# Layer norms of a four-layer network: the centred input made by a matmul with identity minus 1/128, squared from PSUM

### What is the reference?

```python
def _layernorm(x, axis=-1, eps=1e-05):
    m = jnp.mean(x, axis=axis, keepdims=True)
    v = jnp.var(x, axis=axis, keepdims=True)
    return (x - m) / jnp.sqrt(v + eps)

x = L0_attn_hidden_states
x = x + _L0_attn_ref(_layernorm(x, axis=-1), ...)
x = x + _L0_ffn_ref(_layernorm(x, axis=-1), ...)
...
x = x + _L3_ffn_ref(_layernorm(x, axis=-1), ...)
return x
```

### What was edited?

The eight plain norms get a stage function of their own. Two constants, the identity minus 1/128 and a 128 x 32 block of 1/128, are made once by GpSimd in the load stage. In a norm TensorE multiplies each chunk by the first constant, which gives the centred chunk in PSUM; ScalarE squares it from PSUM, and after the square VectorE copies it from PSUM to SBUF. TensorE's order becomes chunks 0 to 4, the first variance, chunks 5 to 7, the first spread, the second variance, the second spread. The first spread takes banks 5, 6, 7 and 2, and the second one 0, 1, 3 and 4. The norm over 256 values keeps the old function, without the arguments it does not use.

```diff
 load_stage, gpsimd:
+                pool.memset(g.mean[:, :], 1.0 / P).then_inc(ready, 1)
+                pool.memset(over[:, :], 1.0 / P).then_inc(ready, 1)
                 pool.wait_ge(const_in, 16)
                 pool.tensor_copy(g.ident_b[:, :], g.ident[:, :]).then_inc(ready, 1)
-                pool.wait_ge(ready, 3)
+                pool.wait_ge(ready, 5)
+                pool.tensor_tensor(g.centre[:, :], g.ident[:, :], over[:, :], ALU.subtract).then_inc(ready, 1)
+                pool.wait_ge(ready, 6)
...
+def norm_stage(nc, g, name, ahead=()):
...
+        centre_ps, var_ps = [bank(i) for i in range(3)], [bank(3), bank(4)]
+        spread = [[bank(i) for i in (5, 6, 7, 2)], [bank(i) for i in (0, 1, 3, 4)]]
...
+                def centre(c):
+                    if c >= 3:
+                        pe.wait_ge(copied, c - 2)
+                    pe.matmul(centre_ps[c % 3], g.centre[:, :], g.xT[:, cols(c)], start=True, stop=True).then_inc(centred, 1)
+
+                def variance(m):
+                    pe.wait_ge(squared, 4 * (m + 1))
+                    for q in range(4):
+                        mm = pe.matmul(var_ps[m][group(q), :], g.mean[:, :], sq[:, cols(4 * m + q)], start=True, stop=True)
+                    mm.then_inc(var_ready, 1)
+
+                def broadcast(m):
+                    pe.wait_ge(inv_done, m + 1)
+                    pe.wait_ge(copied, (6, NCH)[m])
+                    if m == 1:
+                        pe.wait_ge(log_done, 2)
...
+                for c in range(5):
+                    centre(c)
+                variance(0)
+                for c in range(5, NCH):
+                    centre(c)
+                broadcast(0)
+                variance(1)
+                broadcast(1)
...
+                for c in range(NCH):
+                    dve.wait_ge(squared, c + 1)
+                    dve.tensor_copy(g.xn[:, cols(c)], centre_ps[c % 3]).then_inc(copied, 1)
+                dve.wait_ge(copied, NCH)
+                scale(0)
+                scale(1)
...
+                def square(c):
+                    act.wait_ge(centred, c + 1)
+                    act.activation(sq[:, cols(c)], centre_ps[c % 3], ACT.Square).then_inc(squared, 1)
...
+                for c in range(5):
+                    square(c)
+                inverse_root(0)
+                for c in range(5, NCH):
+                    square(c)
+                inverse_root(1)
```

More of the change, by code:

```diff
@@ L95, in load_stage @@
     with Stage(nc, "load") as s:
-        xin = s.sb("xin", [P, NT, P])
+        xin, over = s.sb("xin", [P, NT, P]), s.sb("over", [P, P])
         ps = s.ps("ps", [P, NCH, CH])
@@ L135, in _, with scale, inverse_root @@
                 dve.wait_ge(copied, NCH)
-def norm_stage(nc, g, name, src=None, dst=None, ahead=(), gain=None):
-    src, dst = src or [g.xT[:, :]], dst or [g.xn[:, :]]
-    k = len(src)
+def norm_stage(nc, g, name, ahead=()):
+    with Stage(nc, name) as s:
+        sq = s.sb("sq", [P, TOK])
+        log, inv, warm = s.sb("log", [P, 2, CH]), s.sb("inv", [P, 2, CH]), s.sb("warm", [P, 1])
+        ps = s.ps("ps", [P, 8, CH])
+        bank = lambda i: ps[:, i, :]
+        centre_ps, var_ps = [bank(i) for i in range(3)], [bank(3), bank(4)]
+        spread = [[bank(i) for i in (5, 6, 7, 2)], [bank(i) for i in (0, 1, 3, 4)]]
+        centred, copied, squared = s.sem("centred"), s.sem("copied"), s.sem("squared")
+        var_ready, log_done, inv_done, inv_spread, scaled, table = (
+            s.sem(x) for x in ("var_ready", "log_done", "inv_done", "inv_spread", "scaled", "table"))
+        cols = lambda c: slice(c * CH, (c + 1) * CH)
+        group = lambda q: slice(32 * q, 32 * q + 32)
+        with nc.Block() as block:
+            @block.sync
+            def _(sp):
+                for weights in ahead:
+                    weights.load(sp)
+            @block.tensor
+            def _(pe):
+                def centre(c):
[12 more added lines that the diff above has]
+                        pe.wait_ge(log_done, 2)
+                    for q in range(4):
+                        mm = pe.matmul(spread[m][q], g.ident[group(q), 32 * q:32 * q + 1].to_broadcast([32, P]),
+                                       inv[group(q), m, :], start=True, stop=True)
+                    mm.then_inc(inv_spread, 1)
+                for c in range(5):
[6 more added lines that the diff above has]
+                broadcast(1)
+            @block.vector
+            def _(dve):
+                def scale(m):
+                    dve.wait_ge(inv_spread, m + 1)
+                    for q in range(4):
+                        x = g.xn[:, cols(4 * m + q)]
+                        dve.tensor_tensor(x, x, spread[m][q], ALU.mult).then_inc(scaled, 1)
+                for c in range(NCH):
[4 more added lines that the diff above has]
+                scale(1)
+                dve.wait_ge(scaled, NCH)
+            @block.scalar
+            def _(act):
+                def square(c):
+                    act.wait_ge(centred, c + 1)
+                    act.activation(sq[:, cols(c)], centre_ps[c % 3], ACT.Square).then_inc(squared, 1)
+                def inverse_root(m):
+                    act.wait_ge(var_ready, m + 1)
+                    act.activation(log[:, m, :], var_ps[m], ACT.Ln, bias=g.eps[:, :]).then_inc(log_done, 1)
+                    act.wait_ge(log_done, m + 1)
+                    act.activation(inv[:, m, :], log[:, m, :], ACT.Exp, scale=-0.5).then_inc(inv_done, 1)
+                act.preload_act_table_set("natural_log_exp_and_others")
+                act.activation(warm[:, :], g.eps[:, :], ACT.Ln).then_inc(table, 1)
+                for c in range(5):
[4 more added lines that the diff above has]
+                inverse_root(1)
@@ L144, in norm_stage, with pair_norm_stage @@
+def pair_norm_stage(nc, g, name, tiles, gain):
+    src = dst = tiles
+    k = len(tiles)
     with Stage(nc, name) as s:
@@ L157, in norm_stage @@
         with nc.Block() as block:
[L158 to L161, removed]
             @block.gpsimd
@@ L211, in scale @@
                             x = dst[i][:, cols(4 * m + q)]
[L212 to L216, removed]
+                            dve.scalar_tensor_tensor(out=x, in0=x, scalar=gain.tiles["lg"][:, i:i + 1],
+                                                     in1=spread[m][q], op0=ALU.mult, op1=ALU.mult).then_inc(scaled, 1)
                 for c in range(NCH):
@@ L222, in _ @@
                 dve.wait_ge(centred, k * NCH)
-                if gain is not None:
-                    dve.wait_ge(gain.here, gain.all)
+                dve.wait_ge(gain.here, gain.all)
                 scale(0)
@@ L2704, in build @@
         g.ones, g.eps = buffer("ones", [P, P]), buffer("eps", [P, 1])
+        g.centre, g.mean = buffer("centre", [P, P]), buffer("mean", [P, 32])
         def weights(layer, stage, at, *items):
@@ L2783, in build @@
             tiles = [xs[:, 0, :], xs[:, 1, :]]
-            norm_stage(nc, g, "m3n", tiles, tiles, gain=out3)
+            pair_norm_stage(nc, g, "m3n", tiles, out3)
             ssm_out_stage(nc, g, "m3o", out3, xs, gate)
```

### What did one profiled run look like?

One profiled execution on the slowest core, in us unless ns is written; L12 is line 12 of the kernel. 1 busy time (PEld: TensorE's weight loads), 2 busy tenths in 40 slices (PEclk: granted clock), 3 DMA queues, 4 the chain that ended last, 5 costly groups with the idle time before them and its releaser, 6 DMA issues. The chain is left out here.

```text
span 3163.0 us, 43653 instructions
## 1 busy us (share of the span) xinstructions
PE 2625.5 (83%) x15621; PEld 968.3 (31%) x15621; DVE 2361.1 (75%) x2857; ACT 1894.3 (60%) x3264; POOL 1453.6 (46%) x2030
## 2 busy tenths in 40 slices
PE   7799999996588589999999429678777786998776
PEld 3122222222256322222222218223222332333222
DVE  6899999985255499999997622679999975446578
ACT  3599999994132379999999105655555541115443
POOL 4666666640654466666662047047777740000000
PEclk9699999998888789999999659879999998999898
DMA  4111111116233301111111321200000000000000
GB/s 123 45 26 28 27 29 26 29 36 119 49 94 101 110 19 26 27 30 27 26 29 40 95 70 35 88 28 21 7 7 14 7 1 0 0 0 12 0 1 27
DMA packets 160320, 117.14 MB, mean 37 GB/s; under 512 B 65301, under 2 KB 138901, under 8 KB 159856
## 3 DMA queue, kind: packets, MB, share of 16 engines
q1 hardware_dynamic: 123312, 75.29, 9.4%
q0 software_dynamic: 36800, 39.15, 4.6%
HBM read 64.26 MB, written 45.67 MB: 35 GB/s over the span
## 5 line engine op out<-in xcount | busy, mean ns | idle before, releaser
L774 DVE TENSOR_REDUCE a_att_mx<-a_att_s 128x2 f32<-128x1024 f32 x960 | 1119.2, 1218 | 90.1 <-PE a_att_s L649 87.9
L753 ACT ACTIVATE a_att_pt<-a_att_st 128x512 f32<-128x512 f32 x2048 | 1085.1, 604 | 74.2 <-PE a_att_st L678 58.8
L678 PE MATMUL a_att_st<-a_qst,a_kst 50*128 50x512 bf16 x2048 | 650.5, 386 | 5.4 <-ACT a_att_pt L753 2.0
L649 PE MATMUL a_att_s<-a_kst,a_qst 48*128 48x512 bf16 x2048 | 585.3, 396 | 61.5 <-PEq L312 32.0
L665 PE MATMUL a_att_av<-a_att_pt,a_att_vst 128*32 128x256 f32 (+1 forms) x7168 | 629.4, 423 | 8.4
L2341 POOL TENSOR_TENSOR g_xn<-m2s_hs,m2s_cb 128x1024 f32<-128x1024 f32 x128 | 300.9, 2357 | 119.0 <-DVE m2s_hs L2308 65.5
L678 PEld LDWEIGHTS a_att_st<-a_qst,a_kst 50*128 50x128 bf16 x2048 | 152.4, 94 | 547.3 <-ACT a_att_pt L753 455.7
L2308 DVE TENSOR_TENSOR_SCAN m2s_hs<-m2s_da,m2s_bps 128x1024 f32<-128x1024 f32 x128 | 292.7, 2287 | 4.4
L530 POOL TENSOR_TENSOR g_area<-g_area 128x512 f32<-128x512 f32 (+3 forms) x256 | 177.8, 695 | 144.2 <-ACT g_area L744 129.1
L665 PEld LDWEIGHTS a_att_av<-a_att_pt,a_att_vst 128*32 128x32 f32 x7168 | 143.3, 108 | 328.7 <-ACT a_att_pt L753 199.2
L2224 PE MATMUL m2s_yps<-g_xn,g_ident 128*128 128x512 f32 x512 | 243.0, 597 | 0.9
(11 more groups left out here) (474 smaller groups left out, 3883.1 us busy)
## 6 DMA issues: line engine op xcount, KB each, us to landing
a_qst<-a_qstk POOLq DMA_DIRECT2D x124, 64.0 KB, 2.3
a_kst<-a_kstk POOLq DMA_DIRECT2D x124, 64.0 KB, 2.4
f_xs<-f_sent SPq DMA_DIRECT2D x20, 396.0 KB, 3.9
a_qstk<-a_qkv_part SPq DMA_DIRECT2D x16, 384.0 KB, 3.4
f_sent<-f0r_zero SPq DMA_DIRECT2D x1, 5148.0 KB, 21.6
a_kstk<-a_qkv_part SPq DMA_DIRECT2D x32, 128.0 KB
a_kstk<-a_qkv_part SPq DMA_DIRECT2D x16, 256.0 KB
g_xn<-a_att_oev SPq DMA_DIRECT2D x256, 16.0 KB
```

The source lines that it names most:

```text
L649: mm = pe.matmul(s1[:, cut % 2, h, :], qst[u][64 * h:64 * h + SPECIAL, qt * P:(qt + 1) * P], kst[u][64 * h:64 * h + SPECIAL, kh * CH:(kh + ...
L678: pe.matmul(st[:, e % 3, :], kst[u][64 * h:64 * h + STACK, kt * P:(kt + 1) * P], qst[u][64 * h:64 * h + STACK, half * CH:(half + 1) * CH], ...
L753: act.activation(pt[:, e % 16, :], st[:, e % 3, :], ACT.Exp, scale=scale).then_inc(exp_done, 1)
L774: dve.tensor_reduce(mx[:, par, 2 * cut:2 * cut + 2], s1[:, cut % 2, :, :], AX.X, ALU.max).then_inc(s1_used, 1)
```

### How fast was the old version?

| | us |
|---|---|
| median of three runs | 3194.35 (3192.10 to 3198.84) |
| the profiled execution, its own time | 3164.65 |
| its span in the trace | 3163.0 |
| TensorE busy | 2625.5 (83%) |
| VectorE busy | 2361.1 (75%) |
| ScalarE busy | 1894.3 (60%) |
| GpSimd busy | 1453.6 (46%) |

### Did it help?

About level: a run takes 0.20% less time than it did.

The changed kernel takes 3188.81 us (median of 17 runs, 3178.90 to 3191.89) against 3193.92 us of the kernel before (17 runs, 3187.30 to 3198.84): a ratio of 0.9980, 95% interval 0.9973 to 0.9988, 4 to 9 us less. The gain is small, and its interval excludes no change.

A forecast was written before the change was run, and what follows sets the result against it. Each plain norm's own chain was taken to bound its stage: second variance near 10.05 us, then a tail of 6.22. Gains of 0 to 2 us over eight stages of 3194 gave no change, 3192.5 us, within 3184 to 3200.

The forecast's parts named there:

- The memset's 0.26 us: Start of each plain norm: the change removes the 0.26 us in which TensorE waits for the memset of its weights.
- VectorE's copy is as dear as the subtraction, and comes after the square: Centring in each norm: VectorE copies each chunk at about 0.69 us, like the subtraction it replaces, only after ScalarE's square.
- Three banks at 2.6 us per three chunks: Centring through three PSUM banks: square 0.63, copy 0.69, matmul and hand-overs about 1.2 us, just TensorE's pace of three matmuls.
- The first spread at 8.9 us, after the copy of the sixth chunk: Middle of each norm: the first spread waits for the sixth chunk's copy, 8.9 us into the stage, against 8.6 before.
- the first variance 0.8 us earlier than before: First half of each norm: with squares straight from PSUM, the first variance comes about 0.8 us earlier.
- The second variance at 10.05 us, as before: Late in each norm: after the centrings and first spread in TensorE's order, it starts near 10.05 us, against 10.03 before.
- The spread of 1.14 us: TensorE, between the first spread's start and the second variance: the spread takes 1.14 us.
- the tail of 6.22 us: End of each norm: from the second variance's start to the end of the last scaling, 6.22 us, unchanged.
- the 0.2 to 0.3 us that "may survive" per stage: Each norm as a whole: gains of 0.2 to 0.3 us may remain, over eight stages 0 to 2 us of 3194.
- The way I named for a larger gain: Each norm: first Ln and Exp finish early, copies never hold the first spread; about 1 us a stage, 3186 us.

### Why the forecast of no change came out 0.1% too slow

**Main cause.** Where TensorE works at the full clock, a norm is 0.45 us shorter, 16.25 to 15.80 us from its table load to its last scaling, which for eight would be 3.6 us. With all norms run five times in both kernels, the changed one was 24.8 us shorter over 40 norms, 0.62 us each, so the norms carry the gain. That eight times 0.62 makes 5.0 us, beside the 5.1 measured, is in part luck, as more of the repeated norms ran at the low clock.

The larger part of the 0.45 is the square taken straight from PSUM: the last square no longer waits for a subtraction of 0.69 us, so the second variance (TensorE's matmuls over the squares of the last four chunks) no longer waits 0.29 us for it. With squares taken from VectorE's copy again the norm took 16.66 us and the kernel 3199.00 us, 2.0 us more than before and within the noise: without that part there was no gain. The memset that TensorE no longer waits for is the smaller part, and its worth depends on the rest. Hoisted alone in the kernel before, it brought the norm to 16.00 us, 0.25 less; put back into the changed kernel, it cost 0.08 us, and 0.37 of the 0.45 stayed. So the two do not simply add.

**The memset's 0.26 us.** I counted it as removed, and that held (first matmul at 0.04 us). It is not a fixed price, though: put back into the changed kernel it cost 0.08 us, as the first square there begins only when ScalarE is through its table load, at 1.4 us with the memset and without it. On that load the Trainium skill ("ScalarE: Activation LUTs", *What ACT_TABLE_LOAD costs*) gives about 1283 ns, and the trace's rows agree with 1.28 us.

**VectorE's copy is as dear as the subtraction, and comes after the square.** That held, at 0.69 us and at 0.60 for the square. That the copy has to follow the square is the program's own wait; the Trainium skill ("PSUM — Partial Sum Buffer", *PSUM bank collisions raise a hardware error*) says that ScalarE and VectorE must not read one bank at once. No run here let them.

**Three banks at 2.6 us per three chunks.** I reckoned that square, copy and hand-overs empty three banks as fast as TensorE fills them. It nearly held: with six chunks ahead of the first variance, as before, TensorE took 5.56 us for them instead of 5.42.

**The first spread at 8.9 us, after the copy of the sixth chunk.** This step failed. The spread, which carries the inverse roots of the first four chunks to all partitions, started at 8.51 us. The copy ended before that, by the trace of the last norm at 3077.09, 8.37 us into the stage, about 0.5 us earlier than I had put it; what held the spread was TensorE's own queue, whose last centring ended at 3077.23. I had put the first variance 0.8 us earlier than before, at 4.8 us, and it started at 4.68. The forecast does not split the rest of the 8.9. One part shows in the traces: the Ln came 1.13 us after the start of the first variance (3073.40 to 3074.53), and in the kernel before 1.37, when ScalarE was still at the square of the sixth chunk:

```profile
3046.95 1.07 PE L180 MATMUL n_ps<-n_sq,n_mean_w 128*32 128x512 f32 x8
...
3047.78 0.63 ACT L234 ACTIVATE n_sq<-g_xn 128x512 f32<-128x512 f32 x1 [0.23 <-DVE g_xn L221]
...
3048.32 0.67 ACT L238 ACTIVATE n_log<-n_ps,g_eps 128x512 f32<-128x512 f32 x1
```

That square now stands behind the Ln, and so did not delay it.

**The second variance at 10.05 us, as before.** It follows from the step before and failed with it: 9.58 us. The spread of 1.14 us was right, and the tail of 6.22 us too. These terms add up to 16.27 us and so to no gain over 16.25; the 0.2 to 0.3 us that "may survive" per stage had no term behind them, and eight times that is 1.6 to 2.4 us, not 0 to 2. They became 0.45 us a norm, 3.6 us at the full clock. The range from 3184 to 3200 us held the measured 3188.81, but it is three times as wide as the gain and could not tell these steps apart.

**The way I named for a larger gain**, that copies never hold the first spread, is what happened. I priced it at 1 us a norm; it gave less than half of that, because the eight centrings and the first variance follow one another on TensorE up to 8.5 us. Even with TensorE free earlier, the spread could not have started before the copy of the sixth chunk ended at 8.37 us. With six and two chunks instead of five and three around the first variance the norm ended only 0.07 us earlier.

**What stays open.** The kernel's time also goes together with the granted clock of TensorE, and the forecast left that out. With the memset put back the norms were 0.08 us longer, yet the kernel took 3183.40 us, 9.5 below the kernel before, at a mean clock of 0.9185 against 0.9147. Of the 5.1 us of the change 3.6 are what the norms give at the full clock. The other 1.5 may go with the clock, inside the norms and out, but for the changed kernel that is not shown, as the clock of the kernel before in its set is not on record. In the two profiled executions the sums of the eight norms differ by 6.7 us, 3.9 of them in two norms of before that met a low clock. Whether the change raises the clock or the build happens to was not settled.

### What carries over to other kernels?

When an elementwise step is moved off the path to the next matmul, count the engine order that remains: the gain is the wait that ended last, not the step's duration. Here a step of 0.69 us left the path and, with the memset kept in both kernels, 0.37 us came back. Where a change is worth some tenths of a microsecond at eight places, repeat the places until the difference stands clear of the runs' spread, and read the stage in the trace beside it, because builds can differ by as much for reasons outside the change: with a memset put back, the norms were 0.08 us longer and the gain over the kernel before 9.5 us instead of 5.1.

### What did the runs show of the hardware?

- A norm that meets TensorE at the low clock costs up to 3 us more than at the full one: 18.91 against 15.88 us in one trace (the memset put back), at granted clocks of 0.77 and 1.00 over the stretch, and 18.80 against 16.25 us in the kernel before, at 0.79 and 1.00. The second norm met it in all six kernels whose norms ran once; which others did changed from trace to trace.
- The whole kernel's time follows the mean clock at about 1.5 us per 0.001 over 16 runs of one build and 1.1 over 19 runs of the same build in another set, and mean clocks of builds that differ by one memset in a norm lay 0.0018 apart (0.9167 and 0.9185, from two sets).
- The stage between the second and the third norm took 275 us in one profiled execution and 307 to 314 us in seven others, these with 25 to 43 us of idle time in front of one group of matmuls that no wait explains. One profile of each kernel would have put 27 us on the wrong side.
- ScalarE's square of 128x512 f32 took 0.60 us from PSUM and 0.63 us from SBUF.
